# Moving a sum of two correction halves from Pool into TensorE's sum over rows

**Profile.** How to read it: one execution, slowest core, us unless ns; L and a number is a source line. 1 busy time by engine, 2 the same in 40 slices (tenths; PEclk the granted TensorE clock), 3 DMA queues, 4 the chain that set the end, 5 groups by cost and what they waited for, 6 DMA issues and landing times.

```text
span 535.9 us, 7375 instructions
## 1 busy us (share of the span) xinstructions
PE 448.5 (84%) x1892; PEld 349.6 (65%) x1892; DVE 446.7 (83%) x639; ACT 338.6 (63%) x561; POOL 270.8 (51%) x647
## 2 busy tenths in 40 slices
PE   0856989796988979799797979979698897979994
PEld 0644767585866758577575857758586675858873
DVE  6769697988979798897979988798997979797553
ACT  3595858496684848757485874849568484955350
POOL 2563754638375461936636392563738456380300
PEclk9979999999999989999999998999999999999998
DMA  8800044424143441424444142442414341210213
GB/s 331 320 1 2 0 157 158 157 84 161 79 166 141 158 158 79 157 78 157 157 151 162 79 158 78 157 157 98 167 78 166 118 157 78 80 79 41 117 79 159
DMA packets 18177, 67.78 MB, mean 126 GB/s; under 512 B 1376, under 2 KB 1760, under 8 KB 18144
## 3 DMA queue, kind: packets, MB, share of 16 engines
q1 hardware_dynamic: 9424, 33.89, 18.0%
q10 hardware_dynamic: 8720, 33.56, 15.5%
HBM read 33.88 MB, written 33.55 MB: 126 GB/s over the span
## 4 chain that ended last, share of the span: by engine, by line
DVE 49%; issue 17%; PE 15%; POOLq 6%; POOL 5%; ACT 1%; DVEq 1%
DVE r_lo L683 14%; PE ps_main L799 12%; DVE stats L638 9%; DVE x_sb L668 7%; POOLq L497 5%; DVE r L709 5%; POOL top_h L553 5%; DVE found L622 3%; DVE top L620 3%; DVE h_lo L676 2%; PE ps_fv L874 2%; POOLq L553 1%; PE ps_top L816 1%; DVE mv L645 1%; DVE sim_rest L616 1%
## 5 line engine op out<-in xcount | busy, mean ns | idle before, releaser
L429 ACT ACTIVATE r_hi<-r_f,r 128x1024 fp32r<-128x1024 f32 x64 | 70.2, 1144 | 122.2 <-POOL r_f L565 122.2
L553 POOL TENSOR_TENSOR top_h<-h_hi,h_lo 128x2 f32 x256 | 54.1, 253 | 140.0 <-issue 134.0
L799 PE MATMUL ps_main<-r_hi,w_lo 128*128 128x512 f32 x256 | 85.3, 415 | 47.2 <-DVE r_lo L683 43.9
L683 DVE SCALAR_TENSOR_TENSOR r_lo<-r_f,r,r_hi 128x1024 fp32r<-128x1024 f32 x64 | 120.6, 1925 | 0.7 <-ACT r_hi L429 0.7
L668 DVE SCALAR_TENSOR_TENSOR x_sb<-ps_main,bias,x_sb 128x1024 f32<-128x1024 f32 x64 | 81.0, 1279 | 20.7 <-PE ps_main L799 20.7
L799 PEld LDWEIGHTS ps_main<-r_hi,w_lo 128*128 128x128 f32 x256 | 46.8, 192 | 69.0 <-DVE r_lo L683 34.8
L389 ACT ACTIVATE h_f<-x_sb,neg_mr,rstd 128x1024 f32<-128x1024 f32 x64 | 78.9, 1233 | 15.2 <-POOL neg_mr L533 15.2
L438 ACT ACTIVATE r_f<-ps_main,relu_bias 128x1024 f32<-128x1024 f32 x64 | 71.3, 1114 | 27.2 <-PE ps_main L799 27.1
L565 POOL COPY r_f<-rho 128x2 f32 x256 | 43.5, 228 | 80.8 <-DVE rho L658 79.7
L638 DVE BATCH_NORM_STATS2 stats<-x_sb 128x6 f32<-128x512 f32 x128 | 81.0, 675 | 3.6 <-DMA x_sb<-x_in 3.6
L799 PE MATMUL ps_main<-r_lo,w_hi 128*128 128x512 f32 x256 | 82.6, 405 | 0.0
(11 more groups left out here) (56 smaller groups left out, 519.6 us busy)
## 6 DMA issues: line engine op xcount, KB each, us to landing
x_sb<-x_in SPq DMA_DIRECT2D x31, 1024.0 KB, 4.9
out<-x_sb ACTq DMA_DIRECT2D x31, 1024.0 KB, 4.0
x_sb<-x_in SPq DMA_DIRECT2D x2, 512.0 KB, 3.8
out<-x_sb ACTq DMA_DIRECT2D x2, 512.0 KB, 2.9
w_t<-w_t_in SPq DMA_DIRECT2D x1, 256.0 KB, 6.7
ident<-ident_in SPq DMA_DIRECT2D x1, 64.0 KB, 5.7
bias<-b_in SPq DMA_DIRECT2D x2, 1.0 KB, 6.1
```

Of the source, the lines that this page charges most:

```text
L429: nc.scalar.activation(r_hi[:, s.k % 2, c], r_f[:, e, c], ACT.Identity, bias=r8[:, g, c, e:e + 1], scale=1.0).then_inc(q["r_hi_ready"], 1)
L553: last = nc.gpsimd.tensor_tensor(top_h[:, sl, :, t:t + 1], h_hi[:, sl, :, bass.ds(v, 1)].bitcast(F32), h_lo[:, sl, :, bass.ds(v, 1)].bitca ...
L683: nc.vector.scalar_tensor_tensor(out=r_lo[:, s.k % 2, c], in0=r_f[:, s.k % 2, c], scalar=r8[:, s.k // 2 % 2, c, s.k % 2:s.k % 2 + 1], in1= ...
L799: mm = nc.tensor.matmul(ps_main[:, u * HALF:(u + 1) * HALF], w[:, c, m * P:(m + 1) * P], y[:, c, nh * HALF:(nh + 1) * HALF], start=(c == 0 ...
```

**Timings so far.**

| | before |
|---|---|
| three runs, median (lowest to highest) | 538.19 us (536.95 to 538.46) |
| span of the profiled execution | 535.9 us |
| PE busy | 448.5 us (84%) |
| DVE busy | 446.7 us (83%) |
| ACT busy | 338.6 us (63%) |
| POOL busy | 270.8 us (51%) |
| chain that ended last: DVE, issue, PE, POOL queue, POOL | 49%, 17%, 15%, 6%, 5% |
| lo_sum on Pool (L520) | 14 times, 2397 ns median |
| matmuls that read lo_sum (L874) | 28, 395 ns median |

**Reference program.**

```python
h = relu(layernorm(x))                  # x: 32 batches, 256 rows x 1024 nodes
fv = h.mean(axis=1)                     # the sum over rows: one value per node
sim = outer(fv, fv) / norm(fv)**2
idx = top_k(sim, 9)[..., 1:]            # 8 neighbours per node
g = symmetric 0/1 adjacency of idx, diagonal 1, divided by its degree
h = relu(g @ (h.T @ adj.T + b1))        # adj here is the 256 x 256 weight
h = g @ (h @ adj.T + b2)
return x + h.T
```

**Modification.** Pool's sum, its tile and its semaphore go. TensorE adds the two low halves of both batches of a pair one by one, and waits for the two low halves instead of the sum.

```diff
-        lo_sum = sb("lo_sum", [P, N], F32R)
...
-            def sum_low(s):
-
-                if s.k < 1 or not s.has(3, B):
-                    return
-                slot = (s.k + 3) % HS
-                pool.wait_ge(q["h_lo_vec"], s.val(1, 3, 1))
-                pool.wait_ge(q["h_lo_pool"], s.val(1, 3, 1))
-                pool.wait_ge(q["fv_ready"], s.pair(1, plus=1))
-                nc.gpsimd.tensor_tensor(lo_sum[:], h_lo[:, slot, 0].bitcast(F32), h_lo[:, slot, 1].bitcast(F32),
-                                        ALU.add).then_inc(q["lo_summed"], 1)
...
                     low_h(s, 1)
-                    sum_low(s)
                     keep_flag(s)
...
-                        slot, summed = (s.k + 2 + e) % HS, e == 0 and s.k >= 2
-                        lows = [lo_sum[:]] if summed else [h_lo[:, slot, c] for c in range(C)]
-                        ready = "hi", "sum" if summed else "lo"
-                        terms += [(e, ready[0] if c == 0 else "", h_hi[:, slot, c]) for c in range(C)]
-                        terms += [(e, ready[1] if n == 0 else "", y) for n, y in enumerate(lows)]
+                        slot = (s.k + 2 + e) % HS
+                        terms += [(e, "hi" if c == 0 else "", h_hi[:, slot, c]) for c in range(C)]
+                        terms += [(e, "lo" if c == 0 else "", h_lo[:, slot, c]) for c in range(C)]
                     for n, (e, first, y) in enumerate(terms):
                         if first == "hi":
                             pe.wait_ge(q["h_hi_ready"], s.val(C, 2 + e, C))
-                        elif first == "sum":
-                            pe.wait_ge(q["lo_summed"], s.pair(0))
                         elif first == "lo":
```

More of the change, by code:

```diff
@@ L171, in gnn_kernel @@
         names = """bn_done aggr_done first_steps first_ready coef_steps coef_ready h_made h_hi_ready
-        h_lo_vec h_lo_pool lo_summed fv_ready fv_copied signed
+        h_lo_vec h_lo_pool fv_ready fv_copied signed
         top_steps idx_ready gathered top_summed top_ready bias_ready r8_steps r8_ready rest_ready
```

**Effect.** Run time went up by 1.5%.

The kernel became slower: 548.02 us (median of four runs, 542.87 to 554.06) against 538.33 us (four runs of the kernel before), a ratio of 1.0148 with a 95% interval of 1.009 to 1.0207. The longest of the four runs counts as a slow one and is left out of the ratio, as are such runs further on; without it the median is 547.04 us. The profiled execution took 549.01 us at a mean granted TensorE clock of 0.945; the one of the kernel before had 0.979. The prediction was 521 us.

What follows compares the result with a forecast made beforehand. VectorE's chain was taken to bound a pair of batches of about 31 us, with Pool and TensorE tied in. Saving 1.2 us in each of 14 pairs made 17 us, giving 521 us, range 511 to 531.

Steps and rivals of the forecast that it cites:

- VectorE waits on Pool in r_lo: Odd step's tail: two r_lo take 5.34 us against 2.47 us in the even step; 2.87 us read as waiting on Pool.
- The subtraction moves up and only the first r_lo is held, to 0.6 us later than before: Pool's next subtraction ends near 286.8, first r_lo near 288.0; the second runs free, saving VectorE about 1.7 us a pair.
- TensorE goes on 1.5 us earlier: After the first half of its product, near 289.4, TensorE was to continue about 1.5 us earlier.
- The added matmuls cost at most 0.63 us a pair, and the copy behind them is level with VectorE: Sum over rows: two more matmuls, at most 0.63 us; ScalarE's copy ends at 299.72, VectorE is free for ranking at 299.84.
- The way to the other side: Moved subtraction and flag copy hold both r_lo as before; matmuls add 14 times 0.5 us, about 545 us; slower had chance 0.09.

**Why the prediction was wrong.**

The kernel took 548.0 us against 538.3 us before, 1.5% slower; 521 us had been predicted. The main cause is an order of work, not an amount: with its sum gone, Pool starts its next 2.4 us subtraction at once, and in 12 of 14 pairs that holds a small VectorE operation ahead of r_lo (r_lo is the two VectorE operations whose results TensorE's next product needs). Most of the saving on VectorE is lost, TensorE's two short waits become one of up to 3.3 us, and its clock falls to 1.2 GHz around most of the long ones. With a wait on Pool that keeps the subtraction behind r_lo, and nothing else altered, the changed kernel took 504.65 us, a ratio of 0.9363 (0.9324 to 0.9403) to the kernel before. What the clock cost was shown by filling TensorE's wait with idle matmuls: 539.7 us, 8.3 us less than 548.0 us (7.3 us less than 547.04 us, the median of the three shorter runs of the changed kernel), with VectorE's small operations held as without them (57.9 us busy together against 57.6 us).

- **VectorE waits on Pool in r_lo: right.** The prediction read 2.87 us of the two r_lo as waiting on Pool's sum and on the subtraction behind it. In the kernel before, r_lo took 120.6 us in 64 operations, and 80.4 us after the change. The Trainium skill's page "SBUF — State Buffer", section "Who interferes with whom", says that a VectorE operation with two SBUF inputs contends with a GpSimd operation that reads SBUF, that tensor_scalar forms can enter modes that contend too, in which whoever issues second is blocked fully, and that an operation with one SBUF input outside those modes does not contend. The traces agree: r_lo and the tensor_scalar were held (the latter 2.42 us instead of 0.17 us), and the statistics were not (2.47 us for four with a subtraction beside them, 2.46 us without).
- **The subtraction moves up and only the first r_lo is held, to 0.6 us later than before: this step failed.** The forecast was that the second r_lo would then run free, 1.7 us a pair. It treated r_lo as the first operation in the way. But two tensor_scalar operations on four elements a partition stand ahead of it in VectorE's program order, with two statistics and the aggregation between them and r_lo. The trace of the kernel before already had one of them held by Pool: 1.77 us, ending with a subtraction. In a pair at the full clock Pool's subtraction ran from 387.81 to 390.19 us and the second small operation from 387.80 to 390.22 us. Counted from the start of the small product on TensorE (280.73 us before, 384.45 us after), the first r_lo let TensorE go on at 8.7 us instead of 6.8 us, so 1.9 us later. The second r_lo ended at 9.7 us instead of 10.1 us: 0.4 us gained where 1.7 us had been forecast. Over the span r_lo and the two small operations together fell from 150.0 to 138.0 us, 12 us, and not by 24 us (14 times 1.7). In 2 of the 14 pairs the small operations got through and r_lo alone was held, about 1 us, which is the forecast's picture.
- **TensorE goes on 1.5 us earlier: failed with it.** In that pair the sum over rows, which follows the product that needs r_lo, began 14.4 us after the same mark, and 14.5 us before the change: 0.1 us gained.
- **The added matmuls cost at most 0.63 us a pair, and the copy behind them is level with VectorE: right.** They cost 0.47 us each pair; added to the kernel before by themselves they made it 544.95 us, 6.5 us slower, and 14 times 0.47 us is 6.6 us. The way to the other side that the prediction named, both holds on r_lo staying and only these matmuls left, gave 545 us. That it lies near 548.0 us is luck: the hold went to other operations, and the time is made of other terms. The matmuls cost 6.5 us; taking the sum off Pool as well, with TensorE's wait filled, gave 5.2 us back (544.95 to 539.72 us); leaving that wait empty cost 8.3 us (539.72 to 548.02 us).
- **The granted clock was left out; the sum put it at nothing without a reason.** The mean went from 0.979 to 0.945. Between 60 and 500 us the lower level shows in nine stretches, 44 us together, against two, 7 us together, before. At the lower level two matmuls took 1.05 us in place of 0.63 us. In three runs of the changed kernel the mean clocks 0.945, 0.953 and 0.960 went with 549.0, 547.0 and 542.9 us. TensorE's idle time for r_lo even fell, from 43.9 us in 28 waits to 35.9 us in 14; what changed is that it came in one piece. Such a wait did not bring the clock down each time: 7 of the 8 waits over 3 us had the lower level in or just behind them, and one of 3.32 us was followed by matmuls at full speed. The Trainium skill's page "TensorE: Matmul & The Clock Gate", section "HAM oscillation — how this bites in real kernels", describes a kernel in which TensorE's waits for DMA put the clock back again and again; here the waits are for VectorE, and this trace shows the same in part of its pairs.

With the second low half left out, so that TensorE had no more matmuls than before, the kernel still took 544.9 us in ten runs and 543.8 us in the eight shorter ones (ratio 1.0095, 1.0057 to 1.0133). The removal on Pool alone was thus a loss, with the lower clock already in it (0.932 to 0.959 in its runs), and the added matmuls are not the whole of it. How the 9.7 us divide between the two to a microsecond stays open, since each alone cost 6.5 us and the two do not add up.

**What to carry to other kernels.**

When work is taken off an engine that works in order, write down what that engine does next and at what time, and put it beside every operation of the engine that it can hold, small ones too; a 0.17 us operation can carry a 2.4 us hold to all behind it. Total idle time of TensorE is not enough to judge a change: look at whether short waits are joined, and at the granted clock around them. An operation that takes ten times as long as its size suggests is a sign of such a hold before any change is made: here one of 1.77 us that takes 0.17 us free. Where a transfer of work frees a slot, a wait that puts the next operation beside work which it does not hold may be worth more than the work removed: here 43 us between 548.0 and 504.65 us. The same wait without the removal was not run.

**What was not expected of the hardware.**

A VectorE tensor_scalar on 128x4 elements took 0.17 us free and 2.42 us beside a Pool subtraction, ending with it, so here the hold went by the length of Pool's operation and not of VectorE's. Four statistics of 128x512 took 2.47 us beside the same subtraction and 2.46 us without it. Ten matmuls that computed nothing of use, 2.49 us in each even step, made the changed kernel 7 to 8 us faster.
